# Output projection and normalisation of seven batches, and two quarters of the mixer's weights, moved beside the last batch's attention heads

**Trace summary.** One profiled execution on the slowest core, in us unless ns is written; L12 is line 12 of the kernel. 1 busy time (PEld: TensorE's weight loads), 2 busy tenths in 40 slices (PEclk: granted clock), 3 DMA queues, 4 the chain that ended last, 5 costly groups with the idle time before them and its releaser, 6 DMA issues. The chain is left out here.

```text
span 2166.6 us, 41731 instructions
## 1 busy us (share of the span) xinstructions
PE 1995.5 (92%) x15544; PEld 1422.7 (66%) x15544; DVE 1440.0 (66%) x1442; ACT 858.5 (40%) x1239; POOL 1177.4 (54%) x837
## 2 busy tenths in 40 slices
PE   6989999999999999999955579989999999899999
PEld 3867777777777777777744338655555554378874
DVE  5126766767676767667665458089999995836555
ACT  1124444444444444444422214276676651133310
POOL 3126667676666766666644431079989993322200
PEclk9999999999999999999975689999999999999999
DMA  4545555555555555555422150040040003001101
GB/s 176 152 137 170 161 178 173 154 179 170 163 168 162 174 174 161 169 166 168 144 87 67 37 182 0 16 104 1 1 117 1 1 16 127 20 6 68 53 1 39
DMA packets 181602, 229.57 MB, mean 106 GB/s; under 512 B 21312, under 2 KB 111936, under 8 KB 175264
## 3 DMA queue, kind: packets, MB, share of 16 engines
q1 hardware_dynamic: 181408, 226.91, 34.0%
HBM read 153.30 MB, written 73.53 MB: 105 GB/s over the span
## 5 line engine op out<-in xcount | busy, mean ns | idle before, releaser
L368 POOL TENSOR_TENSOR a_half<-a_pt 128x1024 f32<-128x1024 f32 x128 | 306.9, 2398 | 373.9 <-ACT a_pt L418 373.9
L418 ACT ACTIVATE a_pt<-a_shift 128x2048 f32<-128x2048 f32 x128 | 245.1, 1915 | 555.7 <-PE a_o L600 460.3
L487 DVE TENSOR_TENSOR a_shift<-a_s,a_neg_rows 128x2048 f32<-128x2048 f32 x128 | 293.3, 2291 | 195.7 <-ACT a_neg_rows L430 195.7
L474 DVE TENSOR_REDUCE a_top<-a_s 128x128 f32<-128x2048 f32 x128 | 293.1, 2290 | 73.7 <-PE a_s L575 73.7
L575 PE MATMUL a_s<-a_q_stack,a_stack 32*128 32x128 f32 x4096 | 163.9, 301 | 48.0 <-DVE a_shift L487 40.2
L575 PEld LDWEIGHTS a_s<-a_q_stack,a_stack 32*128 32x128 f32 x4096 | 138.6, 202 | 93.0 <-DVE a_shift L487 72.8
L534 PE MATMUL a_pj<-p_c_hi,p_wk_hi 128*128 128x512 f32 x448 | 198.5, 443 | 0.0
L963 POOL TENSOR_TENSOR s_even_drive<-s_du,l_rows 128x512 f32<-128x512 f32 x128 | 162.7, 1271 | 64.3 <-DMA s_c_row<-bc_scratch 61.1
L359 POOL TENSOR_TENSOR p_c_lo<-a_raw,p_c_hi 128x512 fp32r<-128x512 f32 x120 | 153.0, 1275 | 73.9 <-ACT p_c_hi L405 73.9
L534 PE MATMUL a_pj<-p_wv_hi,p_c_hi 128*128 128x512 f32 x448 | 185.4, 414 | 0.0
L971 POOL TENSOR_TENSOR s_odd_seen<-s_odd_state,s_c_row 128x512 f32<-128x512 f32 x128 | 162.7, 1271 | 34.0 <-DVE s_odd_state L1102 15.1
(11 more groups left out here) (206 smaller groups left out, 3819.3 us busy)
## 6 DMA issues: line engine op xcount, KB each, us to landing
kv_scratch<-a_k_new SPq DMA_DIRECT2D x128, 256.0 KB, 2.5
kv_scratch<-a_v_new SPq DMA_DIRECT2D x128, 256.0 KB, 3.6
a_stack<-kv_scratch SPq DMA_DIRECT2D x512, 64.0 KB, 2.3
a_v<-kv_scratch SPq DMA_DIRECT2D x32, 1024.0 KB, 6.4
a_raw<-in_ctx SPq DMA_DIRECT2D x120, 256.0 KB, 3.4
a_q_stack<-q_scratch SPq DMA_DIRECT2D x128, 64.0 KB, 2.1
s_c_row<-bc_scratch SPq DMA_DIRECT2D x32, 256.0 KB, 6.0
e_ew_raw<-in_ew SPq DMA_DIRECT2D x8, 1024.0 KB, 4.9
```

The source lines that it names most:

```text
L368: nc.gpsimd.tensor_tensor(half[:], w[:, 0:2], w[:, 2:4], ALU.add).then_inc(halved, 1)
L418: nc.scalar.activation(pt_head(g, p), shift[:].rearrange("p (i n) -> p i n", n=BANK), ACT.Exp).then_inc(exped, 1)
L474: dve.tensor_reduce(top[:], s_ps[:].rearrange("p i n -> p (i n)").rearrange("p (k q) -> p q k", q=L), AX.X, ALU.max).then_inc(blocked, 1)
L487: dve.tensor_tensor(shift[:].rearrange("p (k q) -> p k q", q=L), s_ps[:].rearrange("p i n -> p (i n)").rearrange("p (k q) -> p k q", q=L), ...
```

**Starting point.**

- time, median of 3 runs (lowest to highest): 2168.75 us (2167.66 to 2169.62)
- profiled execution: its time, its span: 2168.71 us, 2166.6 us
- mean granted TensorE clock, share of full speed: 0.959
- busy share: TensorE, VectorE, ScalarE, GpSimd: 92%, 66%, 40%, 54%
- granted clock, 1050 to 1100.7 us (heads of the seventh batch): 0.99
- granted clock, 1137 to 1192 us (heads of the last batch): 0.59

**Task.**

```python
# B 8, L 128, D 512, SKV 2048, H 16, Dh 32
Q, K, V = layernorm(x) @ Wq.T + bq, ctx @ Wk.T + bk, ctx @ Wv.T + bv   # split in heads
attn = softmax(Q @ K.T / sqrt(Dh)) @ V                                 # each batch, each head
x = x + attn @ Wo.T + bo                                               # output projection, residual
xr = layernorm(x) @ w_in + b_in                                        # [8, 128, 2048], the mixer's input projection
xc, res = split(xr, 2)                                                 # 1024 channels each
u = silu(causal_conv(xc)); x_dbl = u @ w_x                             # then the scan, and y * silu(res) @ w_out
...                                                                    # residual, convolution, experts, feed-forward
```

**Change tried.** The output projection, the residual and the normalisation of the first seven batches run in the slots of the last batch's heads: while `h` counts those heads, a batch enters every second head, and each step of it has a lag in heads. The weight tile and the rows live in buffers that outlast attention. Two of the four quarters of the mixer's input weights are loaded, rounded and split there as well. In the last batch the scores of a head are made, reduced and shifted in two halves of two PSUM banks each, so that one half can be written while the other is shifted. The normalising multiplication of these rows is done by ScalarE, from a scale and a shift that VectorE makes. In the mixer's input stage the last batch alone is projected and normalised, between the first four tiles of the input projection and the rest; the order of the quarters is 2, 0, 1, 3. Buffers of the later stages are placed over those of attention, and the weight `ow` of the experts is loaded later, after `pw` has been used. The core of the diff:

```diff
...
+        LAST = H * (B - 1)
+        half_no = lambda h, s: LAST + 2 * h + s
+        HALF = CH // 2
...
+        place_of = lambda s: s_ps[:, HALF * s:HALF * s + HALF, :]
+        EARLY = B - 1
+        batch_at = lambda h, lag: (h - lag) // 2 if h >= lag and (h - lag) % 2 == 0 and (h - lag) // 2 < EARLY else None
+        heads_and_after = range(1, 2 * EARLY + 7)
...
+            def split_mixer_rest(n, k):
+                pool.wait_ge(ln.wi_hi_out, KC * n + k + 1)
+                nc.gpsimd.tensor_tensor(w_lo[:, n, k], raw[:, k], w_hi[:, n, k].bitcast(F32), ALU.subtract)\
+                    .then_inc(ln.wi_lo_out, 1)
...
+            for h in range(H):
+                add_weights(B - 1, h // HG, h % HG, False)
+                if h < B:
+                    add_output_bias(h)
+                if 1 <= h <= KC:
+                    split_mixer_rest(0, h - 1)
+                if B <= h < B + KC:
+                    split_mixer_rest(1, h - B)
...
+            def root(j):
+                act.wait_ge(ln.var_ready, j + 1)
+                nc.scalar.activation(rstd[:, j:j + 1], rstd[:, j:j + 1], ACT.Sqrt).then_inc(ln.root_ready, 1)
+            def normalise(j):
+                act.wait_ge(ln.scaled, j + 1)
+                if j >= 2:
+                    act.wait_ge(ln.turned, j - 1)
+                else:
+                    act.wait_ge(k_stored[j], 16 * 2 * CH * B)
+                nc.scalar.activation(xn[:, j % 2], xres[:, j, :], ACT.Identity, bias=shift_by[:, j:j + 1],
+                                     scale=rstd[:, j:j + 1]).then_inc(ln.normed, 1)
...
+            def mixer_rows(h):
+                if 1 <= h <= KC:
+                    round_mixer_weights(0, h - 1)
+                if B <= h < B + KC:
+                    round_mixer_weights(1, h - B)
+                if batch_at(h, 4) is not None:
+                    root(batch_at(h, 4))
+                if batch_at(h, 5) is not None:
+                    normalise(batch_at(h, 5))
+                if batch_at(h, 7) is not None:
+                    round_turned(batch_at(h, 7))
+            for h in range(H):
+                exponentials(B - 1, h // HG, h % HG, False, h >= 1)
+                if h + 1 < H:
+                    widen_negative(LAST + h + 1)
+                    copy_last_negative(h + 1)
+                    mixer_rows(h + 1)
+            for h in heads_and_after[H - 1:]:
+                mixer_rows(h)
...
+            def top_of_half(h, s):
+                dve.wait_ge(scored, half_no(h, s))
+                dve.wait_ge(top_turned, half_no(h - 1, s) if h >= 2 else LAST + 1)
+                dve.tensor_reduce((top_late if s else top)[:], place_of(s).rearrange("p i n -> p (i n)")
+                                  .rearrange("p (k q) -> p q k", q=L), AX.X, ALU.max).then_inc(blocked, 1)
+            def negative_of_halves(h):
+                dve.wait_ge(top_turned, half_no(h, 1))
+                dve.wait_ge(widened, LAST + h)
+                dve.tensor_reduce(neg_max[:], m_ps[:, :2 * L], AX.X, ALU.max, negate=True).then_inc(negated, 1)
+            def shift_half(h, s):
+                dve.wait_ge(rows_out, LAST + h + 1)
+                dve.wait_ge(exped, LAST + h)
+                dve.tensor_tensor(shift[:, in_half(s)].rearrange("p (k q) -> p k q", q=L),
+                                  place_of(s).rearrange("p i n -> p (i n)").rearrange("p (k q) -> p k q", q=L),
+                                  neg_rows[:].unsqueeze(1).to_broadcast([P, HALF * KV, L]), ALU.add)\
+                   .then_inc(shifted, 1)
...
+            def add_output(j):
+                dve.wait_ge(ln.o_made, j + 1)
+                dve.wait_ge(ln.biased, j + 1)
+                dve.tensor_tensor(xres[:, j, :], xres[:, j, :], p_ps[:, 0], ALU.add).then_inc(ln.added, 1)
+            def statistics(j):
+                dve.wait_ge(ln.added, j + 1)
+                dve.bn_stats(stats[:, j, :], xres[:, j, :]).then_inc(ln.chain, 1)
+            def variance(j):
+                dve.wait_ge(ln.chain, 3 * j + 1)
+                dve.bn_aggr(mv[:, j, :], stats[:, j, :]).then_inc(ln.chain, 1)
+                dve.wait_ge(ln.chain, 3 * j + 2)
+                dve.tensor_scalar(rstd[:, j:j + 1], mv[:, j, 1:2], EPS, None, ALU.add).then_inc(ln.var_ready, 1)
+            def scale_and_shift(j):
+                dve.wait_ge(ln.root_ready, j + 1)
+                dve.reciprocal(rstd[:, j:j + 1], rstd[:, j:j + 1]).then_inc(ln.chain, 1)
+                dve.wait_ge(ln.chain, 3 * j + 3)
+                dve.scalar_tensor_tensor(out=shift_by[:, j:j + 1], in0=mv[:, j, 0:1], scalar=-1.0, in1=rstd[:, j:j + 1],
+                                         op0=ALU.mult, op1=ALU.mult).then_inc(ln.scaled, 1)
+            def rest_of_turned(j):
+                dve.wait_ge(ln.hi_out, j + 1)
+                dve.tensor_tensor(xn_lo[:, j], p_ps[:, 1].rearrange("p (k l) -> p k l", k=KC),
+                                  xn_hi[:, j].bitcast(F32), ALU.subtract).then_inc(ln.lo_out, 1)
+            def mixer_rows(h):
+                if batch_at(h, 5) is not None:
+                    scale_and_shift(batch_at(h, 5))
+                if batch_at(h, 3) is not None:
+                    add_output(batch_at(h, 3))
+                    statistics(batch_at(h, 3))
+                if batch_at(h, 4) is not None:
+                    variance(batch_at(h, 4))
+                if batch_at(h, 8) is not None:
+                    rest_of_turned(batch_at(h, 8))
+            for h in range(1, H):
+                for s in range(2):
+                    top_of_half(h, s)
+                negative_of_halves(h)
+                mixer_rows(h)
+                for s in range(2):
+                    shift_half(h, s)
+                if h % HG == HG - 1:
+                    finish_group(*((B - 1, h // HG - 1) if h >= HG else (B - 2, GROUPS - 1)), True)
+            mixer_rows(H)
+            mixer_rows(H + 1)
             finish_group(B - 1, GROUPS - 1, True)
...
+            def half_scores(h, s):
+                pe.wait_ge(stack_in[h % RING], 64 * (H // RING * (B - 1) + h // RING + 1))
+                pe.wait_ge(q_in[h // HG], 64 * B)
+                pe.wait_ge(shifted, half_no(h - 1, s) if h >= 2 else LAST + 1)
+                for j in range(KV):
+                    for i in range(HALF):
+                        r = HALF * s + i
+                        mm = pe.matmul(place_of(s)[:, i, j * P:(j + 1) * P], stack[quarter(r), h % RING, j * P:(j + 1) * P],
+                                       q_stack[quarter(r), h, :], start=True, stop=True, tile_position=(DH * r, 0))
+                mm.then_inc(scored, 1)
+            def turn_half(h, s):
+                pe.wait_ge(blocked, half_no(h, s))
+                pe.wait_ge(negated, LAST + h)
+                pe.transpose(m_ps[:, s * L:(s + 1) * L], (top_late if s else top)[:], ident[:]).then_inc(top_turned, 1)
+            def turn_last_negative(h):
+                pe.wait_ge(widened, LAST + h + 1)
+                pe.wait_ge(rows_out, LAST + h)
+                pe.transpose(m_ps[:, 2 * L:3 * L], neg_wide[:], ident[:]).then_inc(neg_turned, 1)
...
+            def project_output(h, lag, ks):
+                j = batch_at(h, lag)
+                if j is not None:
...
+                    for k in ks:
+                        mm = pe.matmul(p_ps[:, 0], at[:, j % 2, k], wo[:, k, :], start=(k == 0), stop=(k == KC - 1))
+                    if ks[-1] == KC - 1:
+                        mm.then_inc(ln.o_made, 1)
+            def turn_normalised(h):
+                j = batch_at(h, 7)
+                if j is not None:
+                    pe.wait_ge(ln.normed, j + 1)
...
+                    for k in range(KC):
+                        mm = pe.transpose(p_ps[:, 1, k * L:(k + 1) * L], xn[:, j % 2, k * P:(k + 1) * P], ident[:])
+                    mm.then_inc(ln.turned, 1)
+            weigh_last(B - 1, 0, 0, False)
+            for h in range(1, H):
+                for s in range(2):
+                    half_scores(h, s)
+                turn_half(h, 0)
+                turn_normalised(h)
+                project_output(h, 2, (1,))
+                turn_half(h, 1)
+                project_output(h, 2, (2,))
+                turn_last_negative(h)
+                weigh_last(B - 1, h // HG, h % HG, False)
+                project_output(h, 1, (0,))
+                project_output(h, 2, (3,))
             for i in range(CH):
                 weigh(B - 1, GROUPS - 1, i, False)
+                if i == 1:
+                    turn_normalised(H + 1)
+            for h in heads_and_after[H + 1:]:
+                turn_normalised(h)
...
+            def round_w(s):
+                act.wait_ge(wi_in[s], 16)
+                act.wait_ge(i_made, G * KC * (s + 1))
+                nc.scalar.copy(wi_hi[:, s], wi_raw[:, s]).then_inc(ln.wi_hi_out, 1)
...
+            def project(n):
+                c, g = tiles[n]
+                if n >= 4:
```

(172 more changed lines are left out.)

303 lines of the change are left out of this document (129 added, 174 removed).

**Forecast.** The prediction took the last batch's heads as one serial chain at a low TensorE clock, then 59.3 us without overlap. Net 48 us from moved work plus 12 from heads made 60 saved: 2109 us, range 2092 to 2132.

**After the run.**

| | before | after |
| --- | --- | --- |
| time, median (lowest to highest) | 2169.18 us (2167.66 to 2170.64), 4 runs | 2111.61 us (2106.85 to 2113.07), 4 runs |
| profiled execution: its time, its span | 2168.71 us, 2166.6 us | 2113.07 us, 2111.2 us |
| mean granted TensorE clock | 0.959 | 0.978 |

What follows compares the result with a forecast made beforehand.

Steps and rivals of the forecast that it cites:

- the sum: Whole kernel: 48 us net from the moved work plus 12 us from the heads, 60 us saved, 2109 us.
- the main reason of the forecast: After the last batch's heads: seven of eight output projections and normalisations, half the weight split move beside heads; 52 us go.
- the other terms: Last batch's own normalisation in the mixer's stage, about 4.5 us back; its 15 heads, 12 to 15 us saved.
- Only a group's end, a store and a stage's start stay between heads and projection, about 7 us of 59.: From last weighing to first mixer projection: of 59.3 us an estimated 7 us stay, so 52 us go.
- The last batch's own normalisation gives 4.5 us back.: Mixer's input projection: TensorE stops after four tiles for output matmuls, turn and rounding, about 4.5 us back.
- Halves and a higher clock bring the heads to 8.5 us, 12 us in all.: Last batch's heads: halves hide scores under the shift, busier TensorE gets high clock; 8.5 us a head, 12 to 15 saved.
- 11 us a head at the low clock.: Last batch's heads: weighing and output matmuls stand ahead of the next scores; 11 us a head at the low clock.
- The way to a slower kernel, 13.3 us a head: Last batch's heads: low clock and ScalarE's extra work delay turns; 57 us lost against 48 gained, 2178 us; chance 0.04.

**Why the prediction was right.**

The main cause is the one that carried the sum: the serial stretch between attention and the mixer's input projection is gone. From the end of the last head's shift to the first projection it took 66.3 us before and 13.9 us after: 52.4 us, where the two traces differ by 55.4 in all and the medians by 57.6. With only the scores halved and the normalisation left in the mixer's stage, the stretch stayed at 66.5 us and the kernel took 2160.6 us, 9.9 us less than before; with the work moved and the scores whole, it took 2110.19 us. Moving the seven batches needs the weights ready as well: with the weights split in the mixer's stage again, the first projection came 26.8 us behind the last shift, held by GpSimd's split, and the kernel took 2118.45 us against 2111.61. So the main reason of the forecast was right. That its time, 2109 us, came so close to 2111.61 is partly luck: the other terms had errors that cancel.

- *Only a group's end, a store and a stage's start stay between heads and projection, about 7 us of 59.* From the last weighing's end (1235.2) to the first projection it was 4.9 us, so 54.5 us went and not 52. About 2 us of this came back just ahead of it: from the last shift's end to that weighing's end it took 9.1 us, and 7.0 before.
- *The last batch's own normalisation gives 4.5 us back.* This step was too small. TensorE's timeline of the changed kernel shows the two stops:

```profile
1244.49 3.60 PE L1111 MATMUL m_op<-l_wo,m_at 128*128 128x512 f32 x8
1247.53 0.79 PE L1103 MATMUL m_ip<-l_x_hi,l_w_hi 128*128 128x512 f32 x1
...
1258.46 0.66 PE L1117 MATMUL m_tp<-l_ident,m_xn 128*128 128x128 f32 x4 [2.15 <-ACT m_xn L1031]
1260.81 0.53 PE L1103 MATMUL m_ip<-l_x_hi,l_w_hi 128*128 128x512 f32 x1 [1.70 <-DVE l_x_lo L1063]
```

  Its output matmuls held the projection for 3.0 us (1244.49 to 1247.53) and the wait for its rows for 4.7 us more (1256.14 to 1260.81), and the clock had fallen when matmuls went on (0.55 in the next 3.7 us): eight of them came 0.42 us apart in place of 0.23. Together that is some 9 us, an estimate from 3.0, 4.7 and eight times 0.2. The price was read without ScalarE's queue, whose timeline in the changed kernel shows what stood ahead of the square root:

```profile
1253.50 0.69 ACT L1016 ACTIVATE l_gate<-m_ip,m_bi 128x512 f32<-128x512 f32 x1 [7.45 <-DMA l_dsk<-in_d_skip]
1254.21 1.28 ACT L1028 ACT_TABLE_LOAD   x1
1255.50 0.20 ACT L1028 ACTIVATE m_rstd<-m_rstd 128x1 f32<-128x1 f32 x1
1255.72 1.28 ACT L1016 ACT_TABLE_LOAD   x1
1257.02 0.69 ACT L1016 ACTIVATE l_gate<-m_ip,m_bi 128x512 f32<-128x512 f32 x1
1257.60 0.80 ACT L1031 ACTIVATE m_xn<-l_xres,m_shift_by,m_rstd 128x512 f32<-128x512 f32 x1
```

  The variance was ready at 1249.95, but ScalarE stood at its first gate tile (a piece of the projection's result that it takes out of PSUM), which waited for the small loads of the stage; then come two loads of its function tables (ACT_TABLE_LOAD, 1.28 us each). No run took that wait away by itself, but the one with the weights split in the mixer's stage did so on the way: its projection starts 12.7 us later, and by then the loads have landed.

```profile
1259.63 0.69 ACT L1008 ACTIVATE l_gate<-m_ip,m_bi 128x512 f32<-128x512 f32 x1
...
1263.93 0.20 ACT L1022 ACTIVATE m_rstd<-m_rstd 128x1 f32<-128x1 f32 x1 [2.31 <-DVE m_rstd L1050]
```

```profile
1270.08 0.60 PE L1111 MATMUL m_tp<-l_ident,m_xn 128*128 128x128 f32 x4
1272.22 0.50 PE L1097 MATMUL m_ip<-l_x_hi,l_w_hi 128*128 128x512 f32 x1 [1.54 <-DVE l_x_lo L1057]
```

  There the square root waits only for the variance, TensorE's stop for the rows is 2.1 us and not 4.7, and the matmuls behind it are 0.23 us apart from the second on.
- *Halves and a higher clock bring the heads to 8.5 us, 12 us in all.* The size was nearly right (8.64 us, but 6.5 us in all); the mechanism was half wrong. With the moved work in place and whole scores, the heads took 8.62 us at the same clock of 0.85: the halves give nothing there. The clock does: with matmuls added that nobody reads, and nothing else, the kernel before went from 2168.82 to 2153.75 us, its heads to 8.31 us at a clock of 0.92. The halves, with the new order of turns and weighing, gave heads of 8.30 us at 0.55 without the moved work. Each is worth about 1 us a head by itself, and the two do not add here: in every second head of the trace VectorE's normalisation steps then stand right ahead of the shift, and such heads take 8.8 to 10.0 us with halves or without. The first two steps from maximum to maximum of the changed kernel also took 20.1 us together, at a clock of 0.66, with a wait of 1.04 us for the load of the output bias; that was not foreseen.
- *11 us a head at the low clock.* The working was wrong in one place: 128 matmuls of weighing were taken as two heads' share, and they are four heads'. Whether the price itself was wrong stays open, since no run held the moved work at the low clock. With the halves and without the moved work a head took 8.3 us at 0.55; with both, three heads of the changed kernel took 8.9, 9.4 and 11.2 us at 0.64 to 0.67, the longest with 1 us of waiting for the output bias. The way to a slower kernel, 13.3 us a head, leaned on the same price.
- *Left out: where the operands lie.* The change places the input projection's and the experts' operands elsewhere, and their matmuls start every 0.2267 us and no longer every 0.2333. For the experts' 768 this comes to 5.1 us, and the last stage lost 4.9; with their weight buffers alone placed first, the kernel before took 4.4 us less (ratio 0.9981, 0.9971 to 0.9990). For the projection's 384 the same spacing comes to 2.5 us. Together these 7 us made up for most of what the heads (5.5 us less than forecast) and the last batch's stop (some 5 us more) fell short.

**What to carry to other kernels.**

Work that is serial at the seam of two stages is worth most when it is moved into slots where the engines wait anyway; then look for what would hold the next stage next (here the weights' split, 13 us) and move it along. Where a matmul engine is half idle on a dependency chain, check its granted clock: filling it can shorten the chain, and another cure for the same wait may then give nothing more. Price the last item that stays behind on the queue of every engine that it passes, not by its own steps alone.

**What the runs showed of the hardware.**

- Where matmul operands lie in a partition changes the pace of long trains of 128x512 float32r matmuls, at a granted clock of 1.00: 0.2333 us from start to start in the kernel before, 0.2267 us with the experts' weights placed 103 kB lower (by the sizes of the buffers between), with the same instructions. The input projection's matmuls, whose operands that run left in place, stayed at 0.2333 us in it. The experts' activations moved with the weights, and other places were not tried, so which operand or which address counts stays open.
- A VectorE instruction on 128x1 elements with two inputs in SBUF took 0.16 us where GpSimd was idle (the row below, from the mixer's stage) and 0.34 to 1.51 us in and just after the heads. All seven there started while GpSimd made its addition of 128x1024 elements, and ended within 0.02 us of that addition's end; one ran from 1137.20 to 1138.70 us, and the addition from 1136.33 to 1138.68. The Trainium skill, "SBUF — State Buffer" (section "Who interferes with whom"), says that a VectorE instruction with two inputs in SBUF contends with a GpSimd instruction that reads SBUF, since its second input comes through a read interface that the two share, and that this contention is an exclusive lock; these times agree. No run took GpSimd's work away, so it is not shown by an experiment.

```profile
1255.93 0.16 DVE L1060 SCALAR_TENSOR_TENSOR m_shift_by<-m_mv,m_rstd 128x1 f32<-128x1 f32 x1
```

- More work made a kernel faster: twelve unread matmuls a head took 15.1 us off, with the granted clock of that stretch at 0.92 in place of 0.61 and the order of the rest untouched.
